# Projections and splits of the first two feed-forward units moved into the last two batch steps of the first attention phase

**Profile.** How to read it: one execution, slowest core, us unless ns; L and a number is a source line. 1 busy time by engine, 2 the same in 40 slices (tenths; PEclk the granted TensorE clock), 3 DMA queues, 4 the chain that set the end, 5 groups by cost and what they waited for, 6 DMA issues and landing times.

```text
span 3172.3 us, 71028 instructions
## 1 busy us (share of the span) xinstructions
PE 2903.2 (92%) x20799; PEld 1430.3 (45%) x20799; DVE 2417.1 (76%) x4401; ACT 2090.6 (66%) x4155; POOL 1538.9 (49%) x1714
## 2 busy tenths in 40 slices
PE   6759999999999999999666599999999999999993
PEld 4533444444444444443455334444444444444432
DVE  4558888888888888886476688888888888888852
ACT  2316777777777777776566367777777777777771
POOL 2134555555555555552576545555555555555515
PEclk9969999999999999999766699999999999999996
DMA  3134555555555555552011345555555555555522
GB/s 104 47 102 110 125 124 124 124 124 124 124 124 124 124 124 124 123 123 70 16 39 34 105 109 126 124 124 123 123 123 123 124 124 124 124 124 122 123 72 71
DMA packets 257430, 344.99 MB, mean 109 GB/s; under 512 B 63642, under 2 KB 208558, under 8 KB 238894
## 3 DMA queue, kind: packets, MB, share of 16 engines
q1 hardware_dynamic: 257326, 343.62, 45.0%
HBM read 220.25 MB, written 87.30 MB: 97 GB/s over the span
## 4 chain that ended last, share of the span: by engine, by line
PE 82%; POOL 5%; issue 4%; DVE 4%; ACT 2%; DMA 1%; SPq 1%; POOLq 0%; ACTq 0%; DVEq 0%
PE bank L1052 22%; PE bank L1071 22%; PE bank L1078 21%; PE bank L994 3%; PE bank L1014 3%; PE bank L1003 3%; PE bank L1028 3%; PE bank L1025 2%; DVE negm L1491 1%; POOL rstd L675 1%; ACT pt L1292 1%; POOL nodes L807 1%; PE bank L978 0%; SPq L456 0%; DVE arena L1528 0%
## 5 line engine op out<-in xcount | busy, mean ns | idle before, releaser
L1491 DVE TENSOR_REDUCE negm<-bank 128x1 f32<-128x512 f32 x3072 | 1906.7, 683 | 439.4 <-PE bank L1071 438.1
L1292 ACT ACTIVATE pt<-bank 128x512 f32<-128x512 f32 x3072 | 1667.7, 594 | 635.4 <-PE bank L1078 594.9
L1071 PE MATMUL bank<-arena 96*128 96x512 bf16 x3072 | 1180.6, 385 | 31.3 <-DVE negm L1491 26.6
L1078 PE MATMUL bank<-arena 99*128 99x512 bf16 x3072 | 1170.5, 382 | 11.0 <-ACT pt L1292 7.2
L1052 PE MATMUL bank<-pt,va 128*32 128x512 f32 x6144 | 768.2, 604 | 0.0
L745 POOL TENSOR_TENSOR qparts<-qh,unit 128x512 bf16<-128x512 f32 x96 | 99.9, 1041 | 985.9 <-ACT qh L1301 985.9
L1078 PEld LDWEIGHTS bank<-arena 99*128 99x128 bf16 x3072 | 297.7, 97 | 499.3 <-ACT pt L1292 378.4
L1071 PEld LDWEIGHTS bank<-arena 96*128 96x128 bf16 x3072 | 300.0, 98 | 471.1 <-issue 309.6
L1052 PEld LDWEIGHTS bank<-pt,va 128*32 128x32 f32 x6144 | 158.1, 109 | 291.7 <-issue 290.0
L758 POOL TENSOR_TENSOR o_low<-o_low,rcp_rows 128x512 f32<-128x512 f32 x96 | 122.8, 1279 | 97.7 <-DMA rcp_rows<-reciprocals_between 97.7
L994 PE MATMUL bank<-nodes,wqk 128*128 (+2 forms) x576 | 140.7, 329 | 16.3 <-DMA wqk<-projections 16.3
(11 more groups left out here) (169 smaller groups left out, 2799.9 us busy)
## 6 DMA issues: line engine op xcount, KB each, us to landing
arena<-parts_between SPq DMA_DIRECT2D x192, 384.0 KB, 5.6
arena<-parts_between SPq DMA_DIRECT2D x192, 256.0 KB, 5.9
parts_between<-qparts SPq DMA_DIRECT2D x96, 384.0 KB, 8.1
parts_between<-kparts SPq DMA_DIRECT2D x96, 384.0 KB, 2.5
xv<-nodes SPq DMA_DIRECT2D x102, 256.0 KB, 2.4
arena<-parts_between SPq DMA_DIRECT2D x192, 128.0 KB, 6.7
rcp_rows<-reciprocals_between SPq DMA_DIRECT2D x768, 32.0 KB, 1.8
wqk<-projections SPq DMA_DIRECT2D x96, 129.0 KB, 2.1
```

Of the source, the lines that this page charges most:

```text
L1071: mm(s_ring[((r * H + h) * C + c) % S_BANKS][:, :], stack_q[r][0:ROWS, h, c * P:(c + 1) * P], stack_k[r][0:ROWS, h, :], start=True, stop=T ...
L1078: mm(t_ring[c % T_BANKS][:, :], stack_k[tr_][0:ROWS + PARTS, th, c * P:(c + 1) * P], stack_q[tr_][0:ROWS + PARTS, th, :], start=True, stop ...
L1292: nc.scalar.activation(pt[:, keep(c, tr_, th), :], t_ring[c % T_BANKS][:, :], ACT.Exp, scale=float(DH) ** -0.5).then_inc(exp_done, 1)
L1491: nc.vector.tensor_reduce(out=negm[:, r, c, h:h + 1], in_=s_ring[((r * H + h) * C + c) % S_BANKS][:, :], op=ALU.max, axis=AX.X, negate=Tru ...
```

**Timings so far.**

| what | value |
|---|---|
| time, median of 3 runs | 3180.15 us (3174.51 to 3180.65) |
| time of the profiled execution | 3174.11 us |
| span of the profiled execution | 3172.3 us |
| TensorE matmul (PE) busy | 2903.2 us, 92% |
| VectorE (DVE) busy | 2417.1 us, 76% |
| ScalarE (ACT) busy | 2090.6 us, 66% |
| GpSimd (POOL) busy | 1538.9 us, 49% |
| PE busy, 177.40 to 207.20 us | 10.33 of 29.80 us |
| POOL busy, 177.40 to 207.20 us | 16.82 of 29.80 us |
| DVE busy, 207.20 to 226.60 us | 17.82 of 19.40 us |

**Task.**

```python
x = x + attn_a(layernorm(x), k, v)     # per batch: softmax((q k^T) * scale) v
x = x + ffn(layernorm(x), ...)         # 6 nodes, each an 8-head attention
x = x + attn_b(layernorm(x), ...)      # 16 heads, window of 33
x = x + ffn(layernorm(x), ...)

# ffn, per node c: sources are earlier nodes, wq/wk/wv of that node
q = ew[c, 0] * (nodes[in_q] @ We[eq] + be[eq])
k = ew[c, 1] * (nodes[in_k] @ We[ek] + be[ek])
v = ew[c, 2] * (nodes[in_v] @ We[ev] + be[ev])
nodes[c] = act_w[c] * mha(q, k, v, Wq[c], Wk[c], Wv[c], Wo[c]) + q
```

**Change tried.** The steps v = -2 and v = -1 of the first feed-forward layer are no longer run on SyncE, GpSimd, TensorE and ScalarE (VectorE keeps them). Their work is placed in the attention's batch steps 7 and 8 (`B - 1` and `B`). Unit 0's query projection stands ahead of step 7's first scores, its key projection ahead of that step's third scores. Unit 1's both projections stand in step 8, ahead of the last turn of the normalised output. On GpSimd the order is: split of unit 0's queries, root for batch 6, split of unit 0's keys, root for batch 7, splits of unit 1. SyncE stores unit 0's parts and loads unit 1's projection weights (into the same `wqk`) in the loop round of batch 6, and loads unit 0's stacks after the last store of `nodes` has landed, ahead of storing unit 1's parts. The amount of arithmetic is unchanged.

```diff
--- before.py
+++ after.py
@@ -295,9 +296,9 @@
 
             return u + n if not isinstance(u, int) else max(0, min(u + n, UNITS))
 
-        def run(eng, step, after=None):
-
-            for v in range(-AHEAD, FIRST):
+        def run(eng, step, after=None, start=-AHEAD):
+
+            for v in range(start, FIRST):
                 step(v, v % RING)
                 if after:
                     after(v)
@@ -380,14 +381,15 @@
             before = sum(B // 3 + (1 if r < B % 3 else 0) for _ in range(phase))
             return 16 * (before + b // 3 + 1)
 
-        def run_b(eng, step, first=-1):
+        def run_b(eng, step, first=-1, stay=False):
+
 
             for b in range(first, 1):
                 step(b, b % 3)
             with eng.Fori(0, (B - 2) // 3) as i:
                 for k in range(3):
                     step(i * 3 + (1 + k), (1 + k) % 3)
-            for b in (B - 1, B):
+            for b in () if stay else (B - 1, B):
                 step(b, b % 3)
 
         def closing(step, start=None):
@@ -470,17 +472,22 @@
             sp.dma_start(wbd, wb_first).then_inc(tab_st, 16)
             sp.wait_ge(tab_st, 16 * 7)
 
-            for b in range(B):
-                if b + 2 < B:
-                    load_x(b + 2)
-                sp.wait_ge(a_x, C * (b + 1))
-                at_least(sp, node_st, 16 * b)
-                sp.dma_start(tok(xd, b), xa[b % 3]).then_inc(x_st, 16)
-                sp.wait_ge(xt_out, turns(b + 1) + (1 if b + 2 < B else 0) + 1)
-                sp.dma_start(nodes[:, 0, bass.ds(b, 1), :], xa_out_t).then_inc(node_st, 16)
-            sp.wait_ge(x_st, 16 * B)
-
-            def ffn(f, between=None):
+            def first_phase(load_qk, store_parts, load_x=load_x):
+                load_qk(0)
+                for b in range(B):
+                    if b + 2 < B:
+                        load_x(b + 2)
+                    sp.wait_ge(a_x, C * (b + 1))
+                    at_least(sp, node_st, 16 * b)
+                    sp.dma_start(tok(xd, b), xa[b % 3]).then_inc(x_st, 16)
+                    if b == B - 2:
+                        store_parts(0, 0, 0)
+                        store_parts(0, 0, 1)
+                        load_qk(1)
+                    sp.wait_ge(xt_out, turns(b + 1) + (1 if b + 2 < B else 0) + 1)
+                    sp.dma_start(nodes[:, 0, bass.ds(b, 1), :], xa_out_t).then_inc(node_st, 16)
+
+            def ffn(f, between=None, opening=None):
                 def weights(t, c):
                     return t[c if isinstance(c, int) else bass.ds(c, 1), :, :]
 
@@ -581,7 +588,15 @@
                     if live(v - 2):
                         store_sums(v - 2, (r - 2) % RING)
 
-                run(sp, step, between)
+                if opening:
+                    opening(load_qk, store_parts)
+                    load_v(0)
+                    sp.wait_ge(x_st, 16 * B)
+                    sp.wait_ge(node_st, 16 * B)
+                    load_stacks(0, 0)
+                    store_parts(1, 1, 0)
+                    store_parts(1, 1, 1)
+                run(sp, step, between, 0 if opening else -AHEAD)
 
             def load_node(b):
                 at_least(sp, y_full, b - 2)
@@ -621,9 +636,7 @@
                 if b + 3 < B:
                     load_x(b + 3)
 
-            sp.wait_ge(node_st, 16 * B)
-            sp.wait_ge(x_st, 16 * B)
-            ffn(0, first_loads)
+            ffn(0, first_loads, first_phase)
             for b in range(B - 2):
                 stores(b)
 
...
@@ -700,9 +710,8 @@
                 out=flat_bias, in_=flat_bias, compare_op=ALU.is_ge, fill=MASK, base=0, pattern=[[0, HB], [1, KW]],
                 channel_multiplier=-1).then_inc(b_bias, 1)
 
-            own = pool_count[0] - 1
-            run_b(pool, attention_step(own), 0)
-            pool_count[0] = own + 2 * B
+            run_b(pool, attention_step, 0, True)
+            nc.gpsimd.memset(rcp_rows[:, :, :], 0.0).then_inc(rcp_zero, 1)
 
 
             unit_s = unit[:, :].to_broadcast([P, S])
@@ -716,6 +725,25 @@
                     if stage == "m":
                         return 6 * capped(v, AHEAD) + 3 * (v - 1) + base
                     return 6 * (v + AHEAD) + 3 * capped(v, 0) + base
+
+                def split(v, src, parts, full, done, stored, i):
+                    U = UNITS * f + v + AHEAD
+                    n = count(v, "p")
+                    pool.wait_ge(full, U + 1)
+                    at_least(pool, stored, 16 * U)
+                    nc.gpsimd.tensor_tensor(parts[:, 0, :], src, unit_s, ALU.mult).then_inc(pool_own, 1)
+                    pool.wait_ge(pool_own, n + 3 * i + 1)
+                    nc.gpsimd.tensor_tensor(src, src, parts[:, 0, :], ALU.subtract).then_inc(pool_own, 1)
+                    pool.wait_ge(pool_own, n + 3 * i + 2)
+                    nc.gpsimd.tensor_tensor(parts[:, 1, :], src, unit_s, ALU.mult).then_inc(pool_own, 1)
+                    pool.wait_ge(pool_own, n + 3 * i + 3)
+                    nc.gpsimd.tensor_tensor(parts[:, 2, :], src, parts[:, 1, :], ALU.subtract).then_inc(done, 1)
+
+                def split_q(v):
+                    split(v, qh[:, :], qparts, qh_out, q_split, q_parts_st, 0)
+
+                def split_k(v):
+                    split(v, kh[:, :], kparts, kh_out, k_split, k_parts_st, 1)
 
                 def step(v, r):
                     if live(v - 1):
...
@@ -760,14 +775,16 @@
                         pool.wait_ge(o_scaled, 2 * (U + 1))
                         nc.gpsimd.tensor_tensor(o_low[:, r, :], o_low[:, r, :], o_high[:, :], ALU.add).then_inc(o_norm, 1)
                     if live(v + AHEAD):
-                        split(kh[:, :], kparts, kh_out, k_split, k_parts_st, 1)
+                        split_k(v)
 
                 if f == 0:
-                    pool.wait_ge(x_st, 16 * B)
-                    pool.wait_ge(xt_out, 2 * B)
-                    pool.wait_ge(node_st, 16 * B)
-                    nc.gpsimd.memset(rcp_rows[:, :, :], 0.0).then_inc(rcp_zero, 1)
-                run(pool, step, between)
+                    split_q(-AHEAD)
+                    attention_step(B - 1, (B - 1) % 3)
+                    split_k(-AHEAD)
+                    attention_step(B, B % 3)
+                    split_q(1 - AHEAD)
+                    split_k(1 - AHEAD)
+                run(pool, step, between, -AHEAD if f else 0)
                 pool_count[0] = base + 9 * UNITS
 
             over = lambda t: t[:, :].unsqueeze(1).to_broadcast([P, C, D])
@@ -896,11 +913,18 @@
                 return last
 
 
-            def step(b, r):
+            def step(b, r, project_q=None, project_k=None):
                 G, E = live_b(b + 1), live_b(b - 1)
                 k = turns(b)
                 for c in range(C):
                     n = C * b + c
+                    if project_q and (c == 0 and not G and live_b(b) or c == 2 and b == B):
+                        pe.wait_ge(xt_out, k)
+                        for i in range(len(PIECES)):
+                            project_q(b - B + 1, i)
+                    if project_k and c == 2:
+                        for i in range(len(PIECES)):
+                            project_k(b - B + 1, i)
                     if live_b(b):
                         if c == 0:
                             pe.wait_ge(xt_out, queries_out(b))
@@ -915,6 +939,8 @@
                         mm(bank[6][:, :], ones[0:1, :], qn[0:1, :, :].rearrange("p c d -> p (c d)"), start=True, stop=True).then_inc(a_bc, 1)
                     if c == 3 and E:
                         pe.wait_ge(xt_out, k + (1 if G else 0))
+                        if project_k:
+                            pe.wait_ge(kh_out, b - B + 2)
                         pe.wait_ge(xn_done, k + (1 if G else 0) + 1)
                         to_width_first(xa_out).then_inc(xt_full, 1)
                     ob, oc, m = tile_back(b, c, 1)
@@ -964,7 +990,8 @@
             pe.wait_ge(wb_out, 1)
             pe.wait_ge(wc_out, N + 1)
 
-            run_b(pe, step, 0)
+            run_b(pe, step, 0, True)
+            attention_step = step
 
             def ffn(f, between=None):
                 def maxima(u, h):
@@ -1092,7 +1119,12 @@
                             if (h, c) in ((5, 3), (6, 1), (6, 3)) and live(v + 1):
                                 project_v(v + 1, ((0,), (1, 2), (3,))[((5, 3), (6, 1), (6, 3)).index((h, c))])
 
-                run(pe, step, between)
+                if f == 0:
+                    attention_step(B - 1, (B - 1) % 3, project_q, project_k)
+                    attention_step(B, B % 3, project_q, project_k)
+                    for chunks in ((0,), (1, 2), (3,)):
+                        project_v(0, chunks)
+                run(pe, step, between, -AHEAD if f else 0)
 
             side_bank = bank[6]
 
@@ -1244,11 +1276,15 @@
 
         @block.scalar
         def _(act):
-            def step(b, r):
+            def step(b, r, take_q=None, take_k=None):
```

(42 more changed lines are left out.)

**Effect.** About level: a run takes 0.29% less time than it did.

The changed kernel took 3167.49 us (median of 7 runs, 3164.41 to 3169.84) and the kernel before, in the runs beside it, 3176.0 us (median of 7, 3172.19 to 3180.65). The ratio is 0.9971 with a 95% interval of 0.9961 to 0.9981: about 9 us faster, 6 to 12 us by the interval. The profiled execution took 3169.04 us against 3174.11.

The account below looks back on a forecast made before the run. A chain of latencies, no engine, bounds the kernel where the change acts: 17.7 us removed, about 7 us given back, scores 10.7 us earlier, perhaps another 0.5 us from unit 2's weights; 3169 us, 3162 to 3175.5 for 8 cases in 10.

Parts of the forecast that it names:

- an idle chain of latencies: Between the last store of nodes and the first feed-forward scores: without projections and splits there, scores start 17.7 us earlier.
- What is given back: In attention steps 7 and 8, moved work ahead of attention work delays the last turn by about 7 us in all.
- The hold by unit 1's weights: Before the last turn: weights load only after the key split ends near 172.5, taking until about 175.7.
- two projections of 2.84 us: Unit 1's projections, each 2.84 us with its eviction, stand ahead of the last turn, which moves about 7 us in all.
- the predicted 7 and 10.7 us: Last turn moves about 7 us later; first feed-forward scores start at 196.5, 10.7 us earlier.
- Loading unit 2's weights earlier: In the feed-forward layer, the earlier load may give another 0.5 us.
- The loads of the stacks: Ahead of the first scores: must stay in the chain, 10.2 us from issue to scores.
- The root for batch 6: In step 7, behind the query split ending at about 166.5: moves by about 4 us from 162.75.
- The prediction's other outcome: GpSimd's order holds both roots behind whole splits; 29.8 us lengthen the attention, about 3187 us; slower by over 0.2%: 0.05.
- the 5 us that it let come back beside 17.7: In the 3187 us outcome, only 17.7 + 5 us come back against 29.8 us of lengthened attention.
- the predicted 3169 us: Whole kernel: 3169 us, 3162 to 3175.5 for 8 cases in 10; chance of faster by over 0.2% 0.78.

**Why the prediction was right, and where it was wrong.**

**The main cause of the gain was right.** The prediction said that an idle chain of latencies, not an engine, separates the first attention from the first scores of the feed-forward layer, and that unit 0's projections and splits could leave it. From the last store of `nodes` to the first load of the stacks it was 20.06 us and became 2.37 us. These 17.7 us, less what came back elsewhere, are why the kernel went from 3176.0 to 3167.49 us. With unit 0 moved alone and unit 1's projections behind the attention the kernel took 3165.4 us (five runs, without a sixth of 11554.92 us), 0.9957 of the kernel before, against 0.9971 for the change: unit 0's part of the move brings all of the gain.

**What is given back was undersized.** The prediction had the last store of `nodes` move by 7 us, because moved work stands ahead of attention work. Counted from the end of ScalarE's copy of batch 5's turned output, which both traces have just ahead of the moved work, it moved by 11.1 us, and the first scores came 6.0 us earlier instead of 10.7. The missed term is VectorE's normalisation of the attention's output, which the prediction left at its old length. It took 1.13 us before and 4.57 us in the changed kernel, in both batch steps that took moved work, because GpSimd's split begins right behind the root (its two small operations that give the normalisation its factor) and VectorE's instructions stand still beside it. The 11.1 us are made up of 0.75 us for the query projection ahead of the scores, 1.67 us for the root behind the query split, 3.44 and 3.45 us for the two blocked normalisations, and 1.83 us between the first of them and the next statistics; the start and end of the last turn add nothing. The 1.83 us follow from the block too: TensorE idled for 5.71 us and then ran this stretch at a granted clock of 0.50 (1.2 GHz) instead of 1.00 (2.4 GHz); with the splits made to wait, it was 5.80 us again from the normalisation to the next statistics, as before (5.79). How much this adds varies: behind the same blocked normalisation it was 1.29 us with unit 1's projections behind the attention. So 8.7 of the 11.1 us hang on the block. When the splits were made to wait for the normalisations, these took 1.11 us again and the kernel took 3163.63 us; when four unused GpSimd operations were put beside them in the kernel before, they took 4.34 us and it lost 7.1 us (3183.19 against 3176.07).

**The hold by unit 1's weights was right in kind but hidden.** The prediction had unit 1's weights, loaded only behind unit 0's key split, and two projections of 2.84 us with their evictions hold the last turn (TensorE's transposition of the last normalised output). In the changed kernel the two took 1.82 and 1.92 us with their evictions (1.03 and 1.14 us on TensorE, at a granted clock of 1.00) and were over before the blocked normalisation ended (the last eviction at 183.4, the normalisation at 187.6). In the kernel whose splits wait, the hold appears: there the projections run at a granted clock of 0.50 and take 2.83 and 2.86 us with their evictions, the turn starts 4.9 us later than the normalisation would let it, the last store moves by 7.4 us (28.19 against 20.82 us behind the copy) and the first scores come 10.6 us earlier than in the kernel before. So the predicted 7 and 10.7 us lie near what the kernel without the block does. The 7 us are rounded up, though: with the weights there at 175.7 us, two projections of 2.84 us end at 181.4, 6.3 us behind the 175.09 at which the turn started before. The wait for the weights was also longer than its 3.2 us (from 172.5 to 175.7): in the kernel whose splits wait it was 4.2 us from the end of the key split (170.59) to the first projection (174.81).

**The smaller terms.** Loading unit 2's weights earlier was put at 0.5 us; from the first scores to the end of unit 0 it took 22.50 us before and 21.56 us after, 0.94 us less; 0.56 us of that is a wait of TensorE for these weights, which is gone. The loads of the stacks, put at 10.2 us until the scores, took 10.8; the cause of this 0.6 us is open. The root for batch 6 was put 4 us later; its normalisation started 2.4 us later. The prediction's other outcome, in which four projections and four splits all lengthen the attention and the time comes to 3187 us, did not come (the 5 us that it let come back beside 17.7 are from no row): most of each split ran beside attention work, and only the root and the normalisation stood behind GpSimd.

**The gain carries through the feed-forward layer.** The trace has 6.9 us gained at the end of unit 0, and still 6.9 us at ScalarE's copy of the row maxima of unit 46 (1459.03 us before, 1453.61 after, each counted from the copy above). At the same place it is 11.9 us in the kernel whose splits wait and 11.8 us with unit 1's projections behind the attention. Behind this layer the profiled executions drift apart: at the end of the program they are 6.5, 8.6 and 6.1 us ahead. So the end of one execution does not rank the three kernels, and the interval of the measured ratio is 6 to 12 us for the change. The profiled span shrank by 5.1 us, after an attention that reached the moved work 1.5 us later. That the predicted 3169 us lies so near 3167.49 is in part luck: it is 11.2 us under the three runs of before (3180.15 us), and the later 17 runs of the same kernel gave 3176.07 us, from which the same gain would have led to 3164.9.

The Trainium skill, in "SBUF — State Buffer", section "Who interferes with whom", says that VectorE and GpSimd share a pair of SBUF ports which is locked for a whole instruction, that a `tensor_scalar` can enter the two-port modes, in which it contends for that pair, and that a VectorE instruction with one SBUF input outside the two-port modes does not contend. By that rule each of the four VectorE instructions, in such a mode, would wait for a GpSimd operation to end, and the trace agrees: four in 4.56 us beside four GpSimd operations that end at 168.96, 170.19, 171.31 and 172.54 us, while the statistics (0.87 us) kept their length beside a GpSimd operation. The section also gives the pair to whichever issues first. Which of two that was, the trace does not show: the second VectorE instruction is recorded from 168.96 us, 0.08 us ahead of the GpSimd operation at 169.04, but consecutive records of VectorE overlap by 0.08 us in the kernel before too (four of 0.34 us in 1.11), and the first VectorE instruction ends at 169.04 us (168.06 + 0.98), when the GpSimd operation starts.

**What to carry to other kernels.**

Work moved into an idle-looking stretch has to be priced by what runs beside it on the other engines, not only by order and length: a 1.1 us float32 VectorE step between SBUF tiles became 4.6 us beside a GpSimd split, and it stood on the chain. Where such a step is short and on the chain, let the GpSimd work start behind it; holding the splits back cost them about 1.3 us of start and brought the first scores 4.6 us forward in the trace. Move the part that is on the chain, and leave the rest behind it: here unit 1's projections and splits had room behind the attention, and moving them too set the first scores back by 4.6 us.

**What the runs showed of the hardware.**

VectorE's four `tensor_scalar` instructions (128x128 float32, SBUF to SBUF) took 0.34 us each alone and about 1.1 us each beside a dense row of GpSimd operations. One of them in the changed kernel, from a narrow timeline:

```profile
168.96 1.31 DVE L1444 TENSOR_SCALAR arena<-arena,mv,rstd 128x128 f32<-128x128 f32 x1
```

It starts where one GpSimd operation ends (167.92 + 1.04 = 168.96 us) and lasts until the one from 169.04 to 170.19 is over. GpSimd lost nothing by it: its split took 4.62 us with VectorE waiting beside it (167.92 to 172.54) and 4.62 us in the kernel before (184.29 to 188.91). VectorE's statistics from SBUF were not slowed: they took 0.87 us beside GpSimd's operation from 163.19 to 164.35 us, and 0.87 us in the kernel before with GpSimd idle.

The second effect is TensorE's granted clock behind the longer idle time. Stretches (length, busy time of each engine, then granted clock, DMA share, GB/s) behind the turn of batch 6's output, in the kernel before, the changed kernel and the kernel whose splits wait:

```profile
165.30:170.70 5.40, 4.55 (x36) 4.12 (x36) 1.50 (x6) 2.35 (x5) 0.00 (x0) 1.00 0.14 52
```

```profile
172.60:177.30 4.70, 4.53 (x21) 4.50 (x22) 1.10 (x5) 1.75 (x4) 0.00 (x0) 0.50 0.37 112
```

```profile
165.90:171.30 5.40, 4.56 (x36) 4.12 (x36) 1.50 (x6) 2.35 (x5) 4.40 (x4) 1.00 0.01 3
```

TensorE had been idle for 1.46, 5.71 and 2.26 us ahead of them. After the longest idle time it ran 21 matmuls in 4.53 us; in the other two kernels 36 took about as long. With the four unused GpSimd operations in the kernel before, nothing moved, TensorE idled for 4.76 us at this place, and the clock granted in the 3.6 us behind was 0.53.
